# A Perceiver layer on eight cores: when the weight pieces of self-attention are split into high and low parts

## The chip, the cores and the metric

The kernel runs on all eight cores of one Trainium2 chip. Each core holds 4 of the 32 batch elements (256 tokens of 256 features) and runs the same program on its own data; the cores do not exchange anything. The time is the device time of the slowest core, in microseconds. A core has five engines with instruction queues of their own: TensorE (PE; its weight loads are shown as PEld), VectorE (DVE), ScalarE (ACT), GpSimd (POOL) and SyncE (SP), which issues most transfers. TensorE's clock is granted in two levels, 1.2 and 2.4 GHz; the profile gives the granted clock as a share of the full one.

## The reference, cut to what matters

```python
x = x + xattn(layernorm(x), ctx)        # 16 query heads, 4 key/value heads, head size 128, RMS norm, rope, causal + context keys
x = x + selective_scan(layernorm(x))    # 16 states
x = x + ffn(layernorm(x))
# ffn(x): h = rmsnorm(x) * ln1_w; 16-head causal self-attention with wq, wk, wv, wo; residual
#         h = rmsnorm(.) * ln2_w; router over 16 experts, the best 6 of them; shared expert; residual
```

Each sequence has 64 tokens and 128 context tokens. All weights and data are 32-bit floats. The four stages run one behind the other: cross-attention, selective scan, self-attention, mixture of experts.

## The kernel before, in words

The matrix products are split: a 32-bit weight or operand is rounded to a high part, what is left is its low part, and a product is three matrix products, high by high, high by low, low by high (`product`, line 126).

The weights come as 53 pieces, through a ring of 12 slots: pieces 0 to 11 belong to cross-attention, 12 to 27 to self-attention (for each pair of heads one piece with the query and key weights, `qk_piece`, and one with the value and output weights, `vo_piece`), 28 to 52 to the mixture of experts. Each piece of the first two kinds is 128 x 1024 numbers, the others are 128 x 768. A piece is split in two steps: ScalarE rounds it (`Weights.round`, line 110), and VectorE or GpSimd subtracts the high part from it (`Weights.rest`, line 115). The pieces in `POOL_RESTS` are subtracted by GpSimd, the others by VectorE. `Weights.ready` counts the subtractions of each engine, and TensorE waits for that count before it uses a piece. SyncE issues the loads, each as soon as TensorE has read the piece that had the slot before.

The order of each engine's instructions is written out by hand. Cross-attention is eight steps (`run(s)`, s = 0 to 7), each for one group of four query heads and one tile of 128 tokens. In each step ScalarE takes the exponentials, normalises them (line 438), rounds the pieces of `XA_SPLITS[s][0]`, copies the transposed probabilities PT0 (line 458) and the queries, then the output (line 470), and rounds the pieces of `XA_SPLITS[s][1]`. VectorE subtracts the pieces of the first list ahead of its copy PT1 (line 594); GpSimd those of the second list at the end of its step. TensorE transposes the probabilities (line 790), turns the queries of the next step (line 761) into the bank that PT0 was copied from, multiplies with the values (lines 800 and 801), turns the keys (line 768) into the bank that PT1 was copied from, and computes the scores of the next step (line 781). In steps 0 to 5 it also projects queries, context and keys for two steps ahead. In steps 6 and 7 it has inputs of the scan to prepare instead (`first`, with GpSimd's root on line 191, VectorE's normalisation on line 195 and TensorE's turn on line 200).

Each stage begins when all engines have come to the end of the stage before. At the start of self-attention VectorE computes moments and then the normalised tokens `xn` (line 1238), which TensorE transposes; then `X2`, the input of the residual at the end of the stage (line 1241); then the low part of the transposed tokens (line 1245), whose high part ScalarE makes on line 1185. TensorE begins the first projection when that low part is there. On ScalarE the roundings of pieces 18, 19 and 20 stand ahead of line 1185, that of 21 stands ahead of the first exponentials. On GpSimd the subtractions of 18, 19 and 20 stand behind the roots for the normalisation, that of 21 stands behind the normalisation of head 0 (line 1291). In head h, from 1 to 12, ScalarE rounds piece 21 + h between exponentials and the copy of the keys (line 1169), and GpSimd subtracts it behind the normalisation of head h + 1. The qk piece of heads h + 2 and h + 3 and the value piece of the same heads are first used in head h, for even h. So pieces 18 and 19 are first used in head 4, 20 and 21 in head 6, and so on.

Of the kernel before, what the change touches and what calls it, by code (L numbers as in the profile page):

```python
# [42 lines left out]
HEADS = 16  # L43
# [230 lines left out]
XA_LAST = {g: max(s for s, (group, _) in enumerate(XA_ORDER) if group == g) for g in range(NG)}  # L274
TILE0_LAST = max(s for s, (_, t) in enumerate(XA_ORDER) if t == 0)

XA_SPLITS = [([4], [5]), ([6, 7], [8]), ([9], [10]), ([11], [12]), ([13], [14]), ([15], [16]), ([], [17]), ([], [])]
SA_START = [18, 19, 20, 21]
SA_SPLITS = {h: 22 + h - 1 for h in range(1, HEADS - 3)}
UNITS_AHEAD = max(SA_SPLITS.values()) + 1 - ME_FIRST  # L280
ME_SPLITS = list(range(ME_FIRST + UNITS_AHEAD, PIECES))
POOL_RESTS = {j for _, by_pool in XA_SPLITS for j in by_pool} | {*SA_START, *SA_SPLITS.values()}


def cross_attention(nc, X, xd, d, w, tables, first):
# [6 lines left out]
    with ExitStack() as ctx:  # L292
# [95 lines left out]
        def _(act):  # L388
# [56 lines left out]
            def run(s):  # L445
# [3 lines left out]
                normalise(s, 1)  # L449
                for j in XA_SPLITS[s][0]:  # L450
                    w.round(act, j)
# [645 lines left out]
def self_attention(nc, X, X2, d, w, tables):  # L1097
# [5 lines left out]
    with ExitStack() as ctx:  # L1103
# [60 lines left out]
        @block.scalar  # L1164
        def _(act):
            def k_copy(h):
                bank, n = j_use["k", h]
                act.wait_ge(J_full[bank], n + 1)
                act.activation(KT[h % 2][:], J[bank][:, 0:TOKENS], ACT.Copy).then_inc(J_read[bank], 1)

            def exps(h):
                act.wait_ge(nmax_full, h + 1)
                if h >= 2:
                    act.wait_ge(T_full, h - 1)
                for t in range(NT):
                    last = act.activation(PR[h % 2][:, t, :], S[h % 2][:, t * P:(t + 1) * P], ACT.Exp, bias=nmax[h % 2][:, t:t + 1],  # L1176
                                          accum_out=rsum[h % 2][:, t:t + 1])
                last.then_inc(exp_full, 1)

            for j in SA_START[:-1]:  # L1180
                w.round(act, j)
            bank, n = j_use["x"]
            act.wait_ge(J_full[bank], n + 1)
            for c in range(KD):
                last = act.activation(HT[:, HI, c, :], J[bank][:, c * TOKENS:(c + 1) * TOKENS], ACT.Identity, scale=ln1[:, c:c + 1])
            last.then_inc(ht_hi, 1)
            k_copy(0)
            w.round(act, SA_START[-1])
            exps(0)
            k_copy(1)  # L1190
            for h in range(HEADS):
                if h + 1 < HEADS:
                    exps(h + 1)
                if h in SA_SPLITS:
                    w.round(act, SA_SPLITS[h])
                if h + 2 < HEADS:
                    k_copy(h + 2)
                act.wait_ge(pv_done, h + 1)
                if h >= OT_RING:
                    act.wait_ge(wo_done, h - OT_RING + 1)  # L1200
                act.activation(OT[h % OT_RING][:, HI], PO[:, 0:TOKENS], ACT.Copy).then_inc(ot_hi, 1)
# [72 lines left out]
        def _(pool):  # L1274
# [9 lines left out]
            pool.tensor_tensor(rstd[:], mv[:, :, 1], ln_eps[:], ALU.add).then_inc(var_full, 1)  # L1284
            pool.wait_ge(var_full, 3)
            pool.tensor_tensor(rstd[:], rstd[:], mhalf[:], ALU.pow).then_inc(rstd_full, 1)
            for j in SA_START[:-1]:
                w.rest(pool, j)
            for h in range(HEADS):
                pool.wait_ge(rinv_full, h + 1)  # L1290
                pool.tensor_tensor(PR[h % 2][:], PR[h % 2][:], rinv[h % 2][:, :, None].broadcast_to([P, NT, P]), ALU.mult).then_inc(pr_full, 1)  # L1291
                if h == 0:
                    w.rest(pool, SA_START[-1])
                if h - 1 in SA_SPLITS:
                    w.rest(pool, SA_SPLITS[h - 1])

# [429 lines left out]
```

## Time and profile before

| | us |
|---|---|
| median of 3 runs (lowest to highest) | 319.71 (319.69 to 320.06) |
| the profiled execution | 319.55 |
| span of its slowest core, core 4 | 317.8 |
| spans of the other cores | 311.6 to 316.5 |

The profile is of one execution, and its rows are those of core 4 unless another core is named. A timeline row gives the start from the span's beginning, the duration, engine, line, operation, output and input, and how many instructions it merges; in brackets stands how long the engine had been idle and what ended that. Durations of merged rows run from the first start to the last end. The times of a stage are read on that scale: cross-attention ends at about 122 us, the scan at about 169 us, self-attention at about 250 us.

### The profile page before, as it was taken

Reading aid. Unit: us, or ns where it says so; the run is one execution under the profiler, and the core shown is the slowest. Engines: PE = TensorE matmul, PEld = TensorE weight load, DVE = VectorE, ACT = ScalarE, POOL = GpSimd, SP = SyncE. Lnnn points to the kernel's source line nnn. Section 1 sums busy time; section 2 is a strip of 40 time slices with the busy share of each in tenths; the row PEclk is TensorE's granted clock in tenths of the full one; section 3 lists DMA queues with packets and bytes.
Section 4 is the critical chain, followed back from the end, with each engine's and each line's share of the span. In section 5 each row is a group of like instructions: output and inputs, shape, how many; then the busy total and the mean of one; then the engine's idle time right before and its main releaser. Section 6 shows DMA issues by size and latency. Waiting matters only on the chain. (4 is left out here: it accounts for less than half of the span.)

```text
span 317.8 us, 5574 instructions; the slowest of 8 cores (311.6 to 317.8 us)
## 1 busy us (share of the span) xinstructions
PE 264.2 (83%) x1922; PEld 242.4 (76%) x1922; DVE 196.5 (62%) x428; ACT 176.2 (55%) x542; POOL 168.9 (53%) x187
## 2 busy tenths in 40 slices
PE   5429897989999795857865599999999789999995
PEld 4318686878788684646654599999998689999994
DVE  3468767767767348997986444444444355677772
ACT  3253867867876486738504135565554257565631
POOL 3067776976876422545555547576553105343432
PEclk9957999999999799585559799999999999999999
DMA  6898452341143022000000020332232504654001
GB/s 163 195 331 294 74 167 75 115 148 55 66 143 122 1 68 68 0 2 0 0 0 3 0 68 1 132 119 101 99 98 86 167 0 150 184 168 150 2 0 35
DMA packets 11708, 28.98 MB, mean 91 GB/s; under 512 B 2368, under 2 KB 4672, under 8 KB 11456
## 3 DMA queue, kind: packets, MB, share of 16 engines
q1 hardware_dynamic: 10848, 26.16, 26.1%
q0 software_dynamic: 688, 2.39, 3.0%
q8 instruction: 16, 0.26, 0.4%
q14 instruction: 12, 0.10, 0.1%
q10 hardware_dynamic: 144, 0.07, 0.1%
HBM read 29.13 MB, written 0.26 MB: 93 GB/s over the span
## 5 line engine op out<-in xcount | busy, mean ns | idle before, releaser
L110 ACT ACTIVATE w_high<-w_raw 128x1024 fp32r<-128x1024 f32 (+1 forms) x53 | 49.9, 950 | 19.8 <-PEq L889 10.3
L115 POOL TENSOR_TENSOR w_low<-w_raw,w_high 128x1024 fp32r<-128x1024 f32 (+1 forms) x23 | 51.4, 2236 | 10.9 <-ACT w_high L110 10.4
L1554 POOL TENSOR_TENSOR me_HH<-me_hw,me_HH 128x256 fp32r<-128x256 f32 x25 | 22.2, 886 | 37.9 <-ACT me_HH L1456 37.7
L115 DVE TENSOR_TENSOR w_low<-w_raw,w_high 128x768 fp32r<-128x768 f32 (+1 forms) x30 | 37.7, 1258 | 6.4 <-ACT w_high L110 6.3
L126 PE MATMUL sa_J<-sa_HT,w_high 128*128 128x256 f32 x128 | 25.8, 299 | 4.5 <-DVE sa_HT L1245 4.5
L126 PE MATMUL xa_J<-w_high,xa_XT 128*128 128x512 f32 (+1 forms) x64 | 21.4, 387 | 9.2 <-ACT xa_sq L399 4.4
L126 PEld LDWEIGHTS sa_J<-sa_HT,w_high 128*128 128x128 f32 x128 | 20.4, 197 | 4.7 <-DVE sa_HT L1245 4.7
L948 ACT ACTIVATE ss_decay<-si_dt,A 128x126 f32<-128x126 f32 x64 | 19.5, 387 | 7.5 <-POOL si_dt L263 4.7
L1070 PE MATMUL ss_Y<-ident,ss_cs 128*128 128x128 f32 x64 | 17.2, 425 | 7.4 <-POOL ss_cs L1037 7.4
L1037 POOL TENSOR_TENSOR ss_cs<-ss_cy 128x256 f32<-128x256 f32 x14 | 14.4, 1030 | 16.2 <-DVE ss_cy L984 16.2
L997 DVE TENSOR_TENSOR_SCAN ss_state<-ss_decay,ss_bx 128x512 f32<-128x512 f32 x16 | 21.6, 1352 | 2.1 <-POOL ss_bx L1026 2.1
L1291 POOL TENSOR_TENSOR sa_PR<-sa_PR,sa_rinv 128x256 f32<-128x256 f32 x16 | 9.8, 615 | 24.4 <-DVE sa_rinv L1222 24.4
L126 PE MATMUL me_ACC<-w_high,me_HH 128*128 128x256 f32 x100 | 22.4, 287 | 0.2
L1070 PEld LDWEIGHTS ss_Y<-ident,ss_cs 128*128 128x128 f32 x64 | 13.5, 299 | 10.3 <-POOL ss_cs L1037 10.2
L126 PEld LDWEIGHTS xa_J<-w_high,xa_XT 128*128 128x128 f32 x64 | 12.5, 205 | 11.5 <-ACT xa_sq L399 4.6
L1456 ACT ACTIVATE me_HH<-me_hw 128x256 fp32r<-128x256 f32 x25 | 10.4, 416 | 18.8 <-DVE me_hw L1521 18.4
L399 ACT ACTIVATE xa_sq<-xa_J 128x128 f32<-128x128 f32 x56 | 14.8, 296 | 8.2 <-DVE xa_t L530 6.4
L126 PE MATMUL me_G<-me_HT,w_high 128*128 128x256 f32 x100 | 19.0, 284 | 0.4 <-issue 0.4
L1176 ACT ACTIVATE sa_PR<-sa_S,sa_nmax 128x128 f32<-128x128 f32 x32 | 11.5, 363 | 13.6 <-DVE sa_nmax L1217 13.6
L126 PE MATMUL me_U<-me_HT,w_high 128*128 128x256 f32 x100 | 18.9, 282 | 0.0
L1521 DVE TENSOR_TENSOR me_hw<-me_C,me_hu 128x256 f32<-128x256 f32 x22 | 9.3, 425 | 15.1 <-PE me_C L1583 15.0
L126 PE MATMUL sa_J<-sa_HT,w_low 128*128 128x256 f32 x64 | 18.7, 291 | 0.0
(240 smaller groups left out, 879.8 us busy)
## 6 DMA issues: line engine op xcount, KB each, us to landing
w_raw<-w_attn_dram SPq DMA_DIRECT2D x28, 512.0 KB, 4.3
w_raw<-w_moe_dram SPq DMA_DIRECT2D x25, 384.0 KB, 3.4
sel_e<-sel_e_dram POOLq DMA_DIRECT2D x1, 1408.0 KB, 6.4
sel_bc<-sel_bc_dram POOLq DMA_DIRECT2D x1, 768.0 KB, 7.5
xa_ctx_raw<-ctxT_dram SPq DMA_DIRECT2D x2, 256.0 KB, 10.1
X<-x_dram SPq DMA_DIRECT2D x2, 128.0 KB, 8.2
out_dram<-X SPq DMA_DIRECT2D x1, 256.0 KB, 2.2
w_x<-xproj_dram SPq DMA_DIRECT2D x1, 160.0 KB, 11.8
```

The lines of the kernel that those rows point to most:

```text
L110: act.activation(self.part(HI, j), self.raw(j), ACT.Copy).then_inc(self.rounded, 1)
L115: engine.tensor_tensor(self.part(LO, j), self.raw(j), self.part(HI, j), ALU.subtract).then_inc(self.ready(j)[0], 1)
L126: last = pe.matmul(out, lhs(a), rhs(b), start=start and (a, b) == THREE[0], stop=stop and (a, b) == THREE[-1], **kw)
L399: return act.activation(sq[:, head, :], src, ACT.Square, scale=HD ** -0.5, accum_out=ss[s % 2][:, head, :])
L948: last = act.activation(decay[q % DECAY_RING][:, m, :, 1:], inputs[t].dt[:, half, :].rearrange("p (b l) -> p b l", l=LEN)[:, :, 1:], ACT.E ...
L997: dve.tensor_tensor_scan(state[q % RING][:].rearrange("p m t -> p (m t)"), decay[q % DECAY_RING][:].rearrange("p m b l -> p (m b l)"), bx[ ...
L1037: pool.tensor_tensor(cs[q % RING][:], cy[q % RING][:, 0:2, :], cy[q % RING][:, 2:4, :], ALU.add).then_inc(cs_full, 1)
L1070: mm = pe.matmul(Y[:, t, half, :], cs[q % RING][:, m, :], ident[:], start=False, stop=q % PER_HALF == PER_HALF - 1 and m == 1, skip_group_ ...
L1176: last = act.activation(PR[h % 2][:, t, :], S[h % 2][:, t * P:(t + 1) * P], ACT.Exp, bias=nmax[h % 2][:, t:t + 1], accum_out=rsum[h % 2][: ...
L1291: pool.tensor_tensor(PR[h % 2][:], PR[h % 2][:], rinv[h % 2][:, :, None].broadcast_to([P, NT, P]), ALU.mult).then_inc(pr_full, 1)
L1456: act.activation(HH[i % 2][:, HI], hw[i % 2][:], ACT.Copy).then_inc(hh_hi, 1)
L1554: pool.tensor_tensor(HH[i % 2][:, LO], hw[i % 2][:], HH[i % 2][:, HI], ALU.subtract).then_inc(hh_full, 1)
```

## The change

Piece 17 is split earlier within step 6 of cross-attention, by ScalarE and VectorE in place of ScalarE and GpSimd; piece 18 takes its old place at the end of that step. Nothing is split ahead of the first head of self-attention; pieces 19 to 33 are split one per head, in heads 0 to 14 (the subtraction, as before, in the head behind). The loads, the pieces left for the mixture of experts (34 to 52) and the computation are the same.

```diff
-XA_SPLITS = [([4], [5]), ([6, 7], [8]), ([9], [10]), ([11], [12]), ([13], [14]), ([15], [16]), ([], [17]), ([], [])]
-SA_START = [18, 19, 20, 21]
-SA_SPLITS = {h: 22 + h - 1 for h in range(1, HEADS - 3)}
+XA_SPLITS = [([4], [5]), ([6, 7], [8]), ([9], [10]), ([11], [12]), ([13], [14]), ([15], [16]), ([17], [18]), ([], [])]
+SA_SPLITS = {h: 19 + h for h in range(HEADS - 1)}
 UNITS_AHEAD = max(SA_SPLITS.values()) + 1 - ME_FIRST
 ME_SPLITS = list(range(ME_FIRST + UNITS_AHEAD, PIECES))
-POOL_RESTS = {j for _, by_pool in XA_SPLITS for j in by_pool} | {*SA_START, *SA_SPLITS.values()}
+POOL_RESTS = {j for _, by_pool in XA_SPLITS for j in by_pool} | set(SA_SPLITS.values())
...
-            for j in SA_START[:-1]:
-                w.round(act, j)
             bank, n = j_use["x"]
             act.wait_ge(J_full[bank], n + 1)
...
             k_copy(0)
-            w.round(act, SA_START[-1])
             exps(0)
...
-            for j in SA_START[:-1]:
-                w.rest(pool, j)
             for h in range(HEADS):
                 pool.wait_ge(rinv_full, h + 1)
...
-                if h == 0:
-                    w.rest(pool, SA_START[-1])
                 if h - 1 in SA_SPLITS:
                     w.rest(pool, SA_SPLITS[h - 1])
```

## Rows read from the trace of the kernel before

**Rows 1.** The cores: span and mean granted clock

```profile
core 4: 317.8 us, clock 0.914
```

**Rows 2.** TensorE's waits, 122 to 250 us: total, times, longest

```profile
PE ss_Y L1070 <- POOL ss_cs L1037: 7.4, 11, 1.4
PE sa_J L126 <- DVE sa_HT L1245: 4.5, 1, 4.5
```

**Rows 3.** Stretches: length, busy time by engine, granted clock, DMA share, GB/s

```profile
core 4: us, PE busy (x) PEld busy (x) DVE busy (x) ACT busy (x) POOL busy (x), PEclk, DMA share, GB/s
90.00:94.00 4.00, 3.86 (x25) 3.26 (x25) 2.76 (x12) 3.11 (x12) 3.44 (x5) 1.00 0.74 262
...
106.65:110.00 3.35, 3.35 (x12) 2.89 (x13) 1.01 (x2) 0.60 (x1) 0.55 (x1) 0.50 0.00 0
...
173.50:178.00 4.50, 0.00 (x0) 0.00 (x1) 4.45 (x4) 0.00 (x0) 4.50 (x3) 1.00 0.00 0
178.00:181.50 3.50, 3.50 (x17) 3.50 (x18) 0.42 (x1) 0.79 (x2) 1.38 (x1) 0.55 0.00 0
184.60:242.50 57.90, 56.84 (x490) 56.57 (x489) 25.93 (x78) 31.28 (x96) 36.56 (x28) 1.00 0.25 85
```

**Rows 4.** Timeline of the start of self-attention

```profile
172.32 7.06 POOL L115 TENSOR_TENSOR w_low<-w_raw,w_high 128x1024 fp32r<-128x1024 f32 x3
172.39 4.77 DVE L1241 TENSOR_SCALAR X<-X,sa_mv,sa_rstd 128x256 f32<-128x256 f32 x2 [0.28 <-POOL sa_rstd L1286]
...
172.64 0.84 ACT L1185 ACTIVATE sa_HT<-sa_J,ln 128x256 fp32r<-128x256 f32 x2 [0.57 <-PE sa_J L1341]
177.08 0.86 DVE L1245 SCALAR_TENSOR_TENSOR sa_HT<-sa_J,ln,sa_HT 128x256 fp32r<-128x256 f32 x2
...
178.00 0.54 PE L126 MATMUL sa_J<-sa_HT,w_high 128*128 128x256 f32 x2 [4.51 <-DVE sa_HT L1245]
```

**Rows 5.** VectorE's groups by shape, 160 to 200 us: busy, mean ns, idle before

```profile
L1241 DVE TENSOR_SCALAR X<-X,sa_mv,sa_rstd 128x256 f32<-128x256 f32 x2 | 4.8, 2424 | 0.3 <-POOL sa_rstd L1286 0.3
...
L1238 DVE TENSOR_SCALAR sa_xn<-X,sa_mv,sa_rr 128x256 f32<-128x256 f32 x2 | 0.7, 409 | 1.2 <-POOL sa_rr L1283 1.2
```

**Rows 6.** Timeline of cross-attention's step 6

```profile
105.17 1.34 PE L790 MATMUL xa_T<-ident,xa_PR 128*128 128x128 f32 x8 [1.51 <-ACT xa_PR L438]
105.87 0.60 ACT L458 ACTIVATE xa_PT<-xa_T 128x512 f32<-128x512 f32 x1
106.56 0.69 DVE L594 COPY xa_PT<-xa_T 128x512 f32<-128x512 f32 x1 [0.92 <-PE xa_T L790]
106.61 1.06 PE L761 MATMUL xa_T<-ident,xa_qn 128*128 128x128 f32 x4
106.67 0.55 POOL L191 TENSOR_TENSOR si_rstd<-si_rstd,si_mhalf 128x1 f32<-128x1 f32 x1
...
109.17 0.63 PE L768 MATMUL xa_T<-ident,xa_qn 128*128 128x128 f32 x2
...
111.22 0.60 ACT L470 ACTIVATE xa_OT<-xa_PO 128x512 fp32r<-128x512 f32 x1 [2.92 <-PE xa_PO L801]
```

**Rows 7.** Timeline of ScalarE in head 1, of GpSimd at the end of self-attention

```profile
191.58 1.05 ACT L110 ACTIVATE w_high<-w_raw 128x1024 fp32r<-128x1024 f32 x1
192.53 0.38 ACT L1169 ACTIVATE sa_KT<-sa_J 128x256 f32<-128x256 f32 x1
...
238.53 1.83 POOL L115 TENSOR_TENSOR w_low<-w_raw,w_high 128x768 fp32r<-128x768 f32 x1 [0.88 <-ACT w_high L110]
...
250.54 0.10 POOL L1541 MEMSET me_eps<- 128x2 f32 x1 [4.62 <-POOLq L1103]
```

**Rows 8.** Timeline of VectorE's subtractions in cross-attention, the shortest kind and the longest

```profile
22.41 1.23 DVE L115 TENSOR_TENSOR w_low<-w_raw,w_high 128x1024 fp32r<-128x1024 f32 x1
...
61.24 2.67 DVE L115 TENSOR_TENSOR w_low<-w_raw,w_high 128x1024 fp32r<-128x1024 f32 x1 [0.36 <-ACT w_high L110]
```

**Rows 9.** Timeline of step 6 on core 1

```profile
101.63 1.34 PE L790 MATMUL xa_T<-ident,xa_PR 128*128 128x128 f32 x8 [1.51 <-ACT xa_PR L438]
...
104.40 0.38 PE L768 MATMUL xa_T<-ident,xa_qn 128*128 128x128 f32 x2
...
106.01 0.60 ACT L470 ACTIVATE xa_OT<-xa_PO 128x512 fp32r<-128x512 f32 x1 [1.68 <-PE xa_PO L801]
```

## The prediction, made before the changed kernel ran

> **What bounds the kernel now.** First the view of the cores [rows 1]: the time is that of the slowest, core 4, whose span is 317.8 us. The profiled execution as a whole took 319.55 us, so 1.75 us lie around the span; the three runs have a median of 319.71 us, 0.16 us above the execution that I add up from. All cores run the same program, so I follow core 4.
>
> Second, the waits of TensorE from the scan to the end of self-attention [rows 2]. One wait stands out: 4.5 us, once, for VectorE's sa_HT on line 1245, the low part of the normalised tokens. The heads behind it are TensorE's own: from 184.6 to 242.5 us it is busy 56.84 of 57.90 us at full clock [rows 3]. So whatever ends that one wait earlier moves every head, and with them the end; whatever moves among the heads on other engines is hidden as long as TensorE stays that full.
>
> Third, the timeline of the start of self-attention [rows 4]. GpSimd's three low-part subtractions (pieces 18, 19, 20) run as one block from 172.32, 7.06 us long, 2.35 us each. VectorE's two instructions on line 1241 (they make X2, which nobody needs before the end of self-attention) start at 172.39 and take 4.77 us. The groups of VectorE's instructions by shape [rows 5] say how odd that is: the same operation on the same shape takes 409 ns on line 1238 and 2424 ns on line 1241. The 2424 ns are the length of one subtraction, and the second of the two ends at 177.16, where the second subtraction must end (172.32 + 2 x 2.35 = 177.02). I read this as VectorE's instruction standing until GpSimd's current one is through. Line 1245 is queued behind it and starts at 177.08, although its other input, ScalarE's high part on line 1185, was complete at 172.64 + 0.84 = 173.48.
>
> **The change part by part.** *The subtractions leave the start of self-attention.* Then line 1241 costs 2 x 0.41 = 0.82 us and ends at 173.21. Late next is ScalarE's high part at 173.48, whose own wait is for TensorE's transposes and not for the three roundings ahead of it. Line 1245 then starts at about 173.54 in place of 177.08: **-3.54 us** for the first projection. Above that the gain can't go, for the transposes stay where they are; it is nothing if line 1241 is slow for a reason of its own (a rival below).
>
> *The clock behind that wait.* TensorE stood idle from 173.5 to 178.0 us with the clock still granted in full; then, from 178.0 to 181.5, the granted clock averaged 0.55, mostly the 1.2 GHz level, while it was busy without a break [rows 3]. At 2.4 GHz these 3.5 us would have been 3.5 x 0.55 = 1.93 us. With a wait of 0.96 us in place of 4.5 us I take the whole difference, **-1.57 us**; the bounds are 0 (the fall comes all the same, from what the scan left) and 1.57.
>
> *Piece 17 moves forward within step 6, piece 18 takes its old place.* No transfer moves: the loads wait for TensorE alone and stand in SyncE's queue in the same order. Both pieces are there: from 90 to 94 us, 262 GB/s x 4 us = 1.05 MB are pieces 18 and 19, with 17 ahead of them in the queue [rows 3], and step 6's softmax begins after 102 us. At the end of step 6 rounding and subtraction of 18 cost what those of 17 did (ScalarE, then GpSimd), so nothing is added there.
>
> New is ScalarE's rounding of 17 ahead of its copy PT0 (line 458), and VectorE's subtraction ahead of its copy PT1 (line 594) [rows 6]. In steps 0 to 5 TensorE has projections to run meanwhile; step 6 has none left, and this cover is gone. Queued behind the rounding is PT0, at 105.87; TensorE's turn of the queries (line 761) needs the bank that PT0 empties and starts at 106.61, right at its end. A rounding delays what follows on ScalarE by 192.53 - 191.58 = 0.95 us [rows 7]. Everything up to the scores of step 7 and the end of cross-attention hangs on that turn in TensorE's order: **+0.95 us**, and I see no slack that would take it up.
>
> VectorE's part: rounding done at 106.87, subtraction then 1.23 us (as at 22.41) up to 2.67 us (as at 61.24, beside GpSimd's additions) [rows 8]. PT1 then ends between 108.8 and 110.3, the normalisation behind it 0.4 us later. TensorE wants PT1 for the turn of the keys, at 109.17 before and 110.1 after. On core 4 I take 1.5 us and **0**. Core 1, at full clock, comes to that turn 104.40 - 101.63 = 2.77 us after its first transposes, core 4 4.00 us after them [rows 6, 9]; so at full clock the turn is due at 108.9, and up to 1.4 us would show.
> Here a rule speaks against moving a subtraction to VectorE: the Trainium skill, SBUF — State Buffer, section "Who interferes with whom", says that a VectorE instruction with two SBUF inputs waits out a GpSimd instruction that reads SBUF. The short 1.23 us and the long 2.67 us agree with it. By that rule the price in step 6 is the 0.55 us root on line 191, begun at 106.67 [rows 6], so 1.23 + 0.35 us and nothing on the path; by the longest row it would be 2.67 us, still covered on core 4.
>
> *The clock in step 6.* From 106.65 to 110.0 us the granted clock was 0.50 already, and TensorE was busy for all of that stretch before it returned [rows 3]. Now 0.95 us of it will be idle, so the return may be late. What such a stretch costs can be read by comparing core 4 with core 1: first transposes to copy of the output 111.22 - 105.17 = 6.05 us against 106.01 - 101.63 = 4.38 us [rows 6, 9], a difference of 1.67 us. Bounds of what is added: -1.67 (the fall does not happen) to +1.67 (a second such stretch); I take **+0.9**, nearer to a second stretch than to none, for a busy TensorE ended the first.
>
> *One piece per head, 19 to 33 in heads 0 to 14.* Pieces 22 to 33 are split two heads later than before, 19 to 21 in heads 0 to 2. The tightest use is piece 19 in head 4, split in heads 0 and 1; pieces 26 and 27, split in heads 7 and 8, are used in head 12. So no projection waits. ScalarE's new roundings are in heads 0, 13 and 14. Heads 1 to 12 have had a rounding at the same place, and TensorE was busy 56.84 of 57.90 us with it [rows 3]. GpSimd's last subtraction, in head 15, is 1.83 us, against 4.62 us of idle time at the end of the block [rows 7]. If these covers fail, the cost is some tenths once. I take 0. The same number of pieces (34 to 52) stays for the mixture of experts: 0.
>
> **Sum.** -3.54 - 1.57 + 0.95 + 0.9 = -3.26 us: 319.55 becomes 316.3 for this execution, and with the 0.16 us **316.4 us** for the median.
>
> **The rivals.** *The clock after the start stays low.* The price of step 6 moves the start of self-attention against the clock's falls and rises, and the fall may meet the first projections after all. Then the 1.57 us aren't won: 319.7 - 1.7 = 318.0 us. Against it: the clock was still full from 173.5 to 178 us, with TensorE idle [rows 3], and it will now wait 0.96 us there.
> *VectorE is late in step 6.* If the subtraction of 17 is as long as 2.67 us and the low clock sets in only behind the turn of the keys, PT1 makes TensorE wait up to 1.4 us more: 317.8 us. Against it: GpSimd has only two short instructions then.
> *Line 1241 is slow for its own reason* (the write of X2, say), and the change does not do what it seems to do. Then 0 is won and step 6 still pays: 0.95 to 2.6 us, that is 320.7 to 322.3 us, slower. It decides as soon as the gain at line 1245 is below 0.95 us. Against it: both instructions have the length of the subtraction beside them, and line 1238 has the same shape.
> *Gain and price cancel*: a second low stretch in step 6 (+1.67) and a gain of about 2.6 us at the start give 319.7 us.
>
> **How the numbers follow.** Forecast with either outcome of the two clock terms near my values 0.70; clock stays low 0.12; VectorE late 0.10; cancels 0.03; line 1241 for its own reason 0.05. Less than 0.2% (0.64 us) can't be told from no change here. So faster 0.92, same 0.03, slower 0.05. The low end is the sum with no second stretch, 319.71 - 4.16 = 315.5, and some of the case that the first stretch goes too: 315.0. The high end is the rival at 318.0 with some more of a second stretch: 318.4.
>
> **What would show it.** Right: line 1241 at about 0.41 us each; TensorE's wait for line 1245 at about 1 us; the copy on line 458 in step 6 about 0.95 us after the last probability; no rounding or subtraction between the end of the scan and the first head; TensorE as full as before from head 0 to 15. Wrong: line 1241 still above 2 us; a wait of TensorE in a head for w_low; a granted clock of 0.5 through the first projections or through the scores of step 7.

## The result, and the profile after

| | before | after | ratio, 95% interval |
|---|---|---|---|
| first comparison: median (lowest to highest), 4 runs each | 319.70 (317.87 to 320.06) | 314.75 (314.41 to 315.95) | 0.9871 [0.9842, 0.9900] |
| the same two kernels later: 11 and 5 runs | 318.33 (317.85 to 320.12) | 314.34 (313.90 to 314.73) | 0.9863 [0.9838, 0.9887] |
| profiled execution | 319.55 | 314.69 | |
| span of its slowest core | 317.8 (core 4) | 312.9 (core 2) | |

The kernel became faster by 1.3 to 1.4%: the medians lie 4.95 us apart in the first comparison and 3.99 us in the later one. The first median, 314.75 us, lies 1.65 us below the forecast and 0.25 us below the range. One execution of a kernel told below, the one with ten unread products, took 349.63 us with four cores at a granted clock of 0.78 to 0.84, and it stands in no median and no ratio here.

The edit takes lines out of the file, so line 1241 of before is line 1237 of after, 1245 is 1241, 1238 is 1234, 1185 is 1182, and the lines of cross-attention are one lower. The cores come first, as in [rows 1]; columns are span and mean granted clock.

```profile
core 1: 310.3 us, clock 0.923
core 2: 312.9 us, clock 0.911
```

The waits of TensorE on core 2 from the scan to the heads (total, times, longest) answer to [rows 2]: the wait for the low part has gone from 4.5 to 0.9 us, and the scan's wait is what it was.

```profile
PE ss_Y L1069 <- POOL ss_cs L1036: 7.2, 10, 1.4
...
PE sa_J L126 <- DVE sa_HT L1241: 0.9, 1, 0.9
```

The timeline of core 2 where self-attention begins answers to [rows 4], and VectorE's groups by shape (busy, mean ns) to [rows 5].

```profile
172.41 0.73 DVE L1237 TENSOR_SCALAR X<-X,sa_mv,sa_rstd 128x256 f32<-128x256 f32 x2 [0.28 <-POOL sa_rstd L1282]
...
172.65 0.84 ACT L1182 ACTIVATE sa_HT<-sa_J,ln 128x256 fp32r<-128x256 f32 x2 [13.86 <-PE sa_J L1333]
173.53 0.88 DVE L1241 SCALAR_TENSOR_TENSOR sa_HT<-sa_J,ln,sa_HT 128x256 fp32r<-128x256 f32 x2 [0.39 <-ACT sa_HT L1182]
...
174.46 0.51 PE L126 MATMUL sa_J<-sa_HT,w_high 128*128 128x256 f32 x2 [0.95 <-DVE sa_HT L1241]
```

```profile
L1234 DVE TENSOR_SCALAR sa_xn<-X,sa_mv,sa_rr 128x256 f32<-128x256 f32 x2 | 0.7, 410 | 1.2 <-POOL sa_rr L1279 1.2
L1237 DVE TENSOR_SCALAR X<-X,sa_mv,sa_rstd 128x256 f32<-128x256 f32 x2 | 0.7, 409 | 0.3 <-POOL sa_rstd L1282 0.3
```

The two instructions that make X2 take 0.73 us in place of 4.77, 409 ns each, like their twins on line 1234. The low part now waits for ScalarE's high part, as the bracket says, and the first projection for the low part.

The stretches on core 2 (length, busy time by engine, granted clock, DMA share, GB/s) answer to [rows 3]: step 6 of cross-attention, the wait at the start, the first projections, the heads.

```profile
core 2: us, PE busy (x) PEld busy (x) DVE busy (x) ACT busy (x) POOL busy (x), PEclk, DMA share, GB/s
106.60:109.90 3.30, 3.30 (x14) 2.83 (x15) 1.78 (x4) 0.60 (x1) 0.00 (x0) 0.57 0.00 0
172.60:174.46 1.86, 0.91 (x10) 0.72 (x8) 1.42 (x4) 0.84 (x2) 0.00 (x0) 1.00 0.00 0
174.46:178.00 3.54, 3.54 (x30) 3.54 (x30) 0.73 (x2) 0.39 (x1) 0.00 (x0) 1.00 0.00 0
179.20:237.00 57.80, 56.73 (x488) 56.39 (x487) 26.08 (x78) 32.31 (x100) 37.14 (x27) 1.00 0.25 85
```

The first projections have the full clock where before they had 0.55 of it, and the heads are as full as they were. The low stretch of step 6 is there as before. Step 6 on core 2 answers to [rows 6] and the subtraction in it to [rows 8]; under it stands core 1, which had the full clock there, as the core of [rows 9] had.

```profile
104.38 1.35 PE L789 MATMUL xa_T<-ident,xa_PR 128*128 128x128 f32 x8 [1.51 <-ACT xa_PR L437]
...
104.91 1.06 ACT L110 ACTIVATE w_high<-w_raw 128x1024 fp32r<-128x1024 f32 x1
...
105.86 0.59 ACT L457 ACTIVATE xa_PT<-xa_T 128x512 f32<-128x512 f32 x1
105.88 0.55 POOL L191 TENSOR_TENSOR si_rstd<-si_rstd,si_mhalf 128x1 f32<-128x1 f32 x1
106.00 1.23 DVE L115 TENSOR_TENSOR w_low<-w_raw,w_high 128x1024 fp32r<-128x1024 f32 x1 [1.17 <-ACT w_high L110]
...
106.59 0.69 PE L760 MATMUL xa_T<-ident,xa_qn 128*128 128x128 f32 x4 [0.86 <-ACT xa_PT L457]
...
107.14 0.68 DVE L593 COPY xa_PT<-xa_T 128x512 f32<-128x512 f32 x1
...
108.79 0.64 PE L767 MATMUL xa_T<-ident,xa_qn 128*128 128x128 f32 x2
...
111.22 0.60 ACT L469 ACTIVATE xa_OT<-xa_PO 128x512 fp32r<-128x512 f32 x1 [3.30 <-PE xa_PO L800]
```

```profile
103.09 1.34 PE L789 MATMUL xa_T<-ident,xa_PR 128*128 128x128 f32 x8 [1.52 <-ACT xa_PR L437]
...
106.68 0.41 PE L767 MATMUL xa_T<-ident,xa_qn 128*128 128x128 f32 x2
...
108.32 0.60 ACT L469 ACTIVATE xa_OT<-xa_PO 128x512 fp32r<-128x512 f32 x1 [1.75 <-PE xa_PO L800]
```

From the first transposes to the output copy it is 6.84 us on core 2 and 5.23 on core 1, against 6.05 and 4.38 before. The rounding stands between, and it pushes PT0 back, then the turn of the queries, then the output.

The heads changed in one way that the averages hide. The waits of ScalarE between 170 and 250 us on core 2 of the kernel **before** were these:

```profile
ACT w_high L110 <- DMA w_raw<-w_attn_dram: 4.2, 2, 2.6
ACT w_high L110 <- DMA w_raw<-w_moe_dram: 2.3, 3, 0.9
```

Before, ScalarE waits so on all eight cores, 4.0 to 6.5 us in total; the longest single wait is 2.2 to 2.6 us on cores 2, 3 and 6 and 0.9 to 1.1 us on the others. After, it waits for no transfer there on any core.

To add up, each core was cut at the same marks: the first normalisation of step 6, the output copy of step 6, the first statistics of self-attention, the first and the second copy of values, the first normalised tokens of the mixture of experts. From the output copy of step 6 to the scan it is 11.27 us on every core of both kernels, and the scan is 46.64 us long.

| stretch, us | before: mean of 8 cores (range) | after | difference of the means |
|---|---|---|---|
| step 6: normalisation to output copy | 5.65 (5.24 on 6 cores, 6.91 on 2) | 7.04 (6.08 to 6.09 on 3, 7.56 to 7.69 on 5) | +1.39 |
| statistics to low part of the tokens | 7.95 | 4.56 (4.38 or 4.73) | -3.39 |
| low part to first values | 5.77 | 4.16 | -1.61 |
| second values to the mixture of experts | 63.71 (63.27 to 64.87) | 63.33 (63.30 to 63.36) | -0.38 |
| sum | | | -3.99 |

The sum of -3.99 us is also the difference of the later medians (318.33 - 314.34); that the two agree to the last digit is chance, since the medians are of the slowest core and the table is of the mean one. On the two slowest cores alone, core 4 of before and core 2 of after, it is +0.79 for step 6, -4.98 from the statistics to the first values, and +0.08 for the heads. The remaining 0.79 us of their distance is that core 2 came to step 6 earlier (103.52 against 104.31 us), which the change has no part in: within one execution the cores differ there by 3 to 7 us.

### The profile page after: what moved, and what is told of

It reads as the page before. It is cut to its first block and busy times, and to the rows that moved or that the text cites. A ratio compares the mean times of both kernels' runs of the same rounds, so it can differ in the third digit from the quotient of the medians.

```text
span 312.9 us, 5574 instructions; the slowest of 8 cores (308.1 to 312.9 us)
## 1 busy us (share of the span) xinstructions
PE 265.2 (85%) x1922; PEld 243.1 (78%) x1922; DVE 193.7 (62%) x429; ACT 175.3 (56%) x542; POOL 166.5 (53%) x186
## 5 line engine op out<-in xcount | busy, mean ns | idle before, releaser
L115 POOL TENSOR_TENSOR w_low<-w_raw,w_high 128x1024 fp32r<-128x1024 f32 (+1 forms) x22 | 49.1, 2232 | 7.6 <-ACT w_high L110 6.7
L115 DVE TENSOR_TENSOR w_low<-w_raw,w_high 128x768 fp32r<-128x768 f32 (+1 forms) x31 | 38.8, 1255 | 7.4 <-ACT w_high L110 7.4
L126 PE MATMUL sa_J<-sa_HT,w_high 128*128 128x256 f32 x128 | 24.9, 292 | 0.9 <-DVE sa_HT L1241 0.9
```

What stands on the lines that cost most here:

```text
L115: engine.tensor_tensor(self.part(LO, j), self.raw(j), self.part(HI, j), ALU.subtract).then_inc(self.ready(j)[0], 1)
L126: last = pe.matmul(out, lhs(a), rhs(b), start=start and (a, b) == THREE[0], stop=stop and (a, b) == THREE[-1], **kw)
```

## The experiments

The theory at this point: GpSimd's subtractions hold VectorE at the start of self-attention, one subtraction for each instruction of line 1241; the move into step 6 is a price of its own, by ScalarE's rounding; and the heads win something because pieces are rounded two heads later. The rivals: the roundings of ScalarE make the start late; X2 is slow for its own reason; step 6 costs the slowest core nothing. All ranges of the stages below are over the eight cores.

### One, two and three pieces put back at the start

The changed kernel with 19, then 19 and 20, then 19 to 21 split when self-attention begins, and the later pieces one per head in the heads that remain. The edit for one piece:

```diff
-SA_SPLITS = {h: 19 + h for h in range(HEADS - 1)}
+SA_START = [19]
+SA_SPLITS = {h: 20 + h for h in range(HEADS - 2)}
...
+            for j in SA_START:
+                w.round(act, j)
             bank, n = j_use["x"]
...
+            for j in SA_START:
+                w.rest(pool, j)
             for h in range(HEADS):
```

> The changed kernel with ONE piece (19) rounded and subtracted at the start of self-attention again; pieces 20 to 33 in heads 0 to 13. Times from the start of the stage on VectorE; the low part of the tokens (VectorE's last step before the first projection) began at 7.95 us with three subtractions there and begins at 4.4 to 4.7 us with none. Theory (VectorE stands until GpSimd's current subtraction is through): the first of the two instructions that make X2 takes about 2.4 us, the second 0.4 us, and the low part begins at about 5.9 us. Rival (the start is late in proportion to the work put there): both take the same, about 1.1 us, low part at about 5.6 us.

> The changed kernel with TWO pieces (19, 20) rounded and subtracted at the start of self-attention; 21 to 33 in heads 0 to 12. Theory (VectorE stands for one subtraction per instruction, and it has two instructions there): both take about 2.4 us, 4.8 us together, and the low part begins at 7.95 us, just as with three. Rival (proportion): low part at about 6.8 us.

> The step 6 part of the change alone: 17 and 18 split in step 6 as in the changed kernel, and again three pieces (19, 20, 21) at the start of self-attention, 22 to 33 in heads 0 to 11. Theory: low part at 7.95 us as before, the pair of instructions 4.8 us; from the first normalisation of the probabilities in step 6 to the copy of its output 6.1 us where the clock stays full (before 5.24) and about 7.6 us where it falls (before 6.9); in all 320.5 to 322 us against 319.7 before. Rival (step 6 is free and the start alone decides): 319.7 us.

Measured: 317.48, 320.88 and 351.58 us, one run each, beside 318.41 for the kernel before. X2 takes 2.75, 4.77 and 4.77 us in place of 0.73, and the low part starts 5.93, 7.95 and 7.95 us behind the statistics on all eight cores, within 0.02 us. With one piece, on core 3:

```profile
170.95 2.34 POOL L115 TENSOR_TENSOR w_low<-w_raw,w_high 128x1024 fp32r<-128x1024 f32 x1
...
171.02 2.75 DVE L1240 TENSOR_SCALAR X<-X,sa_mv,sa_rstd 128x256 f32<-128x256 f32 x2 [0.28 <-POOL sa_rstd L1285]
173.69 0.86 DVE L1244 SCALAR_TENSOR_TENSOR sa_HT<-sa_J,ln,sa_HT 128x256 fp32r<-128x256 f32 x2
```

With two, on core 5:

```profile
170.09 4.69 POOL L115 TENSOR_TENSOR w_low<-w_raw,w_high 128x1024 fp32r<-128x1024 f32 x2
...
170.16 4.77 DVE L1240 TENSOR_SCALAR X<-X,sa_mv,sa_rstd 128x256 f32<-128x256 f32 x2 [0.28 <-POOL sa_rstd L1285]
```

The 2.75 us are one subtraction and one undisturbed instruction (2.34 + 0.41); the 4.77 are two subtractions, and a third adds nothing, since line 1241 has two instructions only. X2 being slow for its own reason is excluded.

The clock behind the wait follows the same series. From the low part to the first values the eight cores take 4.15 to 4.17 us in the changed kernel, with no subtraction. With one, five cores take 4.13 to 4.16 and three 5.57 to 6.44, and with two or three all take 5.48 to 5.60 (5.44 to 6.28 in the kernel before). On core 1 of the kernel with one, the granted clock was 0.57 from 173.5 to 177.5 us.

With one piece, step 6 shows something that the profile of the changed kernel has not. On cores 1 and 5 the output copy came 8.67 to 8.68 us behind the first normalisation, where other cores at the low clock take 7.43 to 7.69: the low stretch was about twice as long, as core 1 shows.

```profile
core 1: us, PE busy (x) PEld busy (x) DVE busy (x) ACT busy (x) POOL busy (x), PEclk, DMA share, GB/s
103.00:109.00 6.00, 6.00 (x21) 5.17 (x21) 2.04 (x4) 1.07 (x2) 0.00 (x0) 0.50 0.00 0
```

The time of the third kernel was far off what was expected. Its start and its step 6 are as foretold; what went wrong is the heads, 93 to 97 us from the second values to the mixture of experts in place of 63.3. It rounds piece 22 + h in head h, one head earlier than the kernel before did. The waits of its ScalarE between 180 and 250 us on core 2, two of its roundings, and the longest wait of SyncE between 170 and 270 us:

```profile
ACT w_high L110 <- DMA w_raw<-w_attn_dram: 11.6, 2, 5.9
...
ACT w_high L110 <- DMA w_raw<-w_moe_dram: 8.2, 2, 4.2
```

```profile
203.57 1.06 ACT L110 ACTIVATE w_high<-w_raw 128x1024 fp32r<-128x1024 f32 x1 [5.71 <-DMA w_raw<-w_attn_dram]
...
220.39 1.06 ACT L110 ACTIVATE w_high<-w_raw 128x1024 fp32r<-128x1024 f32 x1 [5.87 <-DMA w_raw<-w_attn_dram]
```

```profile
SPq L106 <- PE sa_ACC L126: 74.1, 5, 16.1
```

A load waits until TensorE has read the piece that had the slot, as SyncE's row shows, and ScalarE, standing at the rounding, can't make the keys and exponentials that TensorE needs to go on. So there is a series: rounding piece 22 + h in head h gives 93 to 97 us; 21 + h (the kernel before, the kernel with two pieces here) 63.3 to 66.8; 20 + h and 19 + h 63.3 to 63.4 on every core. The kernel before stood right at the edge, and the change moved away from it.

### The roundings alone put back

The changed kernel; ScalarE rounds 19, 20 and 21 at the start, GpSimd subtracts them in heads 1 to 3 as in the changed kernel.

```diff
+            for j in (19, 20, 21):
+                w.round(act, j)
             bank, n = j_use["x"]
...
-                if h in SA_SPLITS:
+                if h in SA_SPLITS and h > 2:
                     w.round(act, SA_SPLITS[h])
```

> The changed kernel, but ScalarE rounds pieces 19, 20 and 21 at the start of self-attention as in the kernel before, and not in heads 0 to 2; GpSimd's subtractions stay in the heads. Theory (GpSimd's subtractions alone make VectorE late): X2's pair 0.74 us, low part at 4.4 to 4.7 us, in all about 314.8 us like the changed kernel. Rival (ScalarE's roundings ahead of the high part make it late as well): low part 1 us or more later, in all 316 us or more.

Measured: 315.18 us (one run), low part at 4.38 to 4.73 us, X2 0.73 us in all. On core 6:

```profile
169.63 2.95 ACT L110 ACTIVATE w_high<-w_raw 128x1024 fp32r<-128x1024 f32 x3 [10.35 <-PEq L888]
...
172.91 0.74 DVE L1239 TENSOR_SCALAR X<-X,sa_mv,sa_rstd 128x256 f32<-128x256 f32 x2 [0.28 <-POOL sa_rstd L1284]
...
173.51 0.84 ACT L1184 ACTIVATE sa_HT<-sa_J,ln 128x256 fp32r<-128x256 f32 x2 [0.93 <-PE sa_J L1335]
```

ScalarE's roundings cost the start nothing: they end before the transposes arrive. The heads took 62.91 us in place of 63.33, with heads 0 to 2 free of a rounding. In step 6 two cores, 5 and 6, had the longer low stretch here (8.67 us).

### The kernel before, X2 made later

All splits stay where they were; only the two instructions of line 1241 move behind the others of VectorE's head 1.

```diff
-            dve.wait_ge(rstd_full, 1)
-            for t in range(NT):
-                dve.tensor_scalar(X2[:, t, :], X[:, t, :], mv[:, t, 0:1], rstd[:, t:t + 1], ALU.subtract, ALU.mult)
...
+                if h == 1:
+                    dve.wait_ge(rstd_full, 1)
+                    for t in range(NT):
+                        dve.tensor_scalar(X2[:, t, :], X[:, t, :], mv[:, t, 0:1], rstd[:, t:t + 1], ALU.subtract, ALU.mult)
```

> The kernel before with one edit: VectorE makes X2 in head 1 and not ahead of the low part; all pieces are split where they were, three subtractions on GpSimd at the start of self-attention included. Theory (VectorE was late only because the two X2 instructions stood behind those subtractions): low part at 4.4 to 4.75 us from the start of the stage as in the changed kernel, the first projections at full clock, step 6 as before; gain of about 5 us for a core, so about 315 us or a little under the changed kernel. Rival (X2 is slow for a reason of its own, or the work at the start slows the stage in another way): X2's pair still near 4.8 us wherever it stands, or the low part near 7.95 us; in all 317 us or more.

Measured: 313.42 us (312.63 to 313.99, 5 runs), ratio 0.9831 [0.9805, 0.9856]. On core 4:

```profile
169.58 7.03 POOL L115 TENSOR_TENSOR w_low<-w_raw,w_high 128x1024 fp32r<-128x1024 f32 x3
...
170.25 0.84 ACT L1185 ACTIVATE sa_HT<-sa_J,ln 128x256 fp32r<-128x256 f32 x2 [0.92 <-PE sa_J L1342]
...
171.12 0.88 DVE L1242 SCALAR_TENSOR_TENSOR sa_HT<-sa_J,ln,sa_HT 128x256 fp32r<-128x256 f32 x2 [1.76 <-ACT sa_HT L1185]
```

GpSimd's block is as long as before, and it now harms nobody: the low part starts at 4.36 to 4.73 us, and X2 costs 1.01 us in head 1. Moving two instructions that nobody waits for is worth no less than the whole change to the splits. The heads took 63.25 to 65.70 us: with the start earlier, ScalarE's roundings stood waiting longer for their loads, 6.4 us a core between 170 and 250 us in place of 4.9.

### Step 6 put back, the heads one piece behind

The changed kernel with step 6 as before and 18 to 32 in heads 0 to 14, so 33 is left to the mixture of experts.

```diff
-XA_SPLITS = [..., ([15], [16]), ([17], [18]), ([], [])]
-SA_SPLITS = {h: 19 + h for h in range(HEADS - 1)}
+XA_SPLITS = [..., ([15], [16]), ([], [17]), ([], [])]
+SA_SPLITS = {h: 18 + h for h in range(HEADS - 1)}
```

> The self-attention part of the change without the step 6 part: piece 17 at the end of step 6 as in the kernel before, 18 to 32 one per head in heads 0 to 14, piece 33 left to the mixture of experts. Theory: start of self-attention as in the changed kernel (low part 4.4 to 4.75 us), step 6 as before (5.24 us to the output's copy, 6.9 us where the clock falls, and it falls on fewer cores): 0.7 to 1.5 us under the changed kernel, 313.3 to 314.1 us. Rival (step 6 had slack, or piece 33 is late for the mixture): the same as the changed kernel or slower.

Measured: 332.17 us, ratio 1.0428 [1.0402, 1.0454]. This was a miss in the time, and a hit in the stages that it was made for: output copy at 5.24 us on seven cores and 6.91 on one, start at 4.36 to 4.73. The loss is behind them: from the first normalised tokens of the mixture of experts to the end it is 85.0 to 85.5 us in place of 65.1. TensorE's longest wait on core 0 between 240 and 325 us:

```profile
PE me_G L126 <- DVE w_low L115: 15.4, 20, 0.8
```

With one piece less ahead, VectorE's subtractions in the mixture of experts come up to 0.8 us late, for 20 pieces, 15.4 us of the loss; the changed kernel has no such wait on any core. So of the pieces done ahead not one could be spared.

### Unread products ahead of step 6

The kernel just told, and ten products on TensorE, into a bank that nobody reads, ahead of step 6's first transposes.

```diff
+                if s == TILE0_LAST + 1:
+                    keep_warm(pe, J[refill(pe, j_use['scan1'], J_act, J_dve)], ident, 10)
                 p_turn(s, 0)
```

> As no_step6, and TensorE runs ten more products whose result nobody reads in step 6, ahead of the transposes, where it waits some 1.5 us for the probabilities. Theory (the wait in step 6 is what lets the clock fall on some cores, at 1.67 us each): no core falls in step 6, all take 5.2 to 5.3 us from the first normalisation to the output's copy, and the slowest core gains up to 1.67 us: 312 to 313.5 us. Rival (the fall comes from elsewhere): as no_step6.

Measured: 332.66 us (median of 5 runs), ratio 1.0441 [1.0412, 1.0470], the same loss in the mixture of experts. In step 6 the output copy is at 5.72 to 5.75 us on all eight cores: no core has the low stretch any more, and ten products are 0.49 us more than TensorE has idle there.

### Only the rounding of 17 left early

The changed kernel; ScalarE rounds 17 in the middle of step 6, but GpSimd subtracts it, at the end of the step.

```diff
-POOL_RESTS = {j for _, by_pool in XA_SPLITS for j in by_pool} | set(SA_SPLITS.values())
+POOL_RESTS = {j for _, by_pool in XA_SPLITS for j in by_pool} | {17, *SA_SPLITS.values()}
...
-                    w.rest(dve, j)
+                    if j != 17:
+                        w.rest(dve, j)
...
-                for j in XA_SPLITS[s][1]:
+                for j in [*([17] if s == 6 else []), *XA_SPLITS[s][1]]:
```

> The changed kernel with ScalarE's rounding of piece 17 left in the middle of step 6 and its low part moved back from VectorE to GpSimd, at the end of step 6 ahead of 18's. It tells which half of the moved split the step pays for. My theory: the rounding, which stands ahead of ScalarE's copy of the transposed weights, so the first transposed weights come 2.3 and the output copy 6.08 us behind the first normalisation at a full clock, as with both halves. Rival: VectorE's subtraction, and the output copy is back at 5.24. The start of self-attention as in the changed kernel (4.4 to 4.8), unless the two subtractions of GpSimd run into the statistics there.

Measured: 316.69 us (one run), PT0 at 2.33 us as in the changed kernel, and the start of self-attention at 4.38 to 4.73. So the delay of PT0 is the rounding's. The output copy was neither at 6.08 nor at 5.24 but at 6.84, and 7.5 to 7.7 at a low clock. Core 1 shows why:

```profile
103.25 2.36 POOL L115 TENSOR_TENSOR w_low<-w_raw,w_high 128x1024 fp32r<-128x1024 f32 x1
103.32 2.44 DVE L195 TENSOR_SCALAR si_xn<-X,si_mv,si_rstd 128x256 f32<-128x256 f32 x1
...
105.68 0.55 DVE L556 COPY xa_KT<-xa_T 128x384 f32<-128x384 f32 x1
...
107.22 0.60 ACT L469 ACTIVATE xa_OT<-xa_PO 128x512 fp32r<-128x512 f32 x1 [2.50 <-PE xa_PO L801]
```

The same stall at another place: line 195, 0.41 us in the changed kernel, begins 0.07 us behind GpSimd's subtraction and ends 0.15 us behind its end. On VectorE the subtraction takes 1.23 us and holds nobody, so of the two places the change chose the cheaper at full clock (6.08 against 6.84); at the low clock the two come out alike (7.56 to 7.69 against 7.52 to 7.70).

### Step 6 put back, nothing lost behind it

The changed kernel with step 6 as before. Piece 18 goes where 21 was: rounded ahead of head 0's exponentials, subtracted behind head 0's normalisation; 19 to 33 stay in heads 0 to 14.

```diff
-XA_SPLITS = [..., ([15], [16]), ([17], [18]), ([], [])]
+XA_SPLITS = [..., ([15], [16]), ([], [17]), ([], [])]
...
             k_copy(0)
+            w.round(act, 18)
             exps(0)
...
+                if h == 0:
+                    w.rest(pool, 18)
                 if h - 1 in SA_SPLITS:
```

> The changed kernel with the two pieces of step 6 put back as before (17's low part on GpSimd at the end of step 6), 19 to 33 still one per head in heads 0 to 14, and the piece left over, 18, rounded between the copy of head 0's keys and its exponentials and subtracted by GpSimd behind head 0's normaliser, where 21 stood before. My theory: step 6 is a price by itself, paid on every core. Output copy 5.24 us behind the first normalisation of step 6 at a full clock (6.08 in the changed kernel), 6.9 on the one or two cores with a low clock; the start as in the changed kernel (second half of the attention input 0.73 us in total, low part 4.4 to 4.7 behind the statistics); the first MoE input as far behind the second values as now (63.3 us); 312.9 to 313.5 us, 0.9 to 1.4 below the changed kernel. Rival: the slowest core of the changed kernel hides step 6's price in the chance of its start, and the time is that of the changed kernel, 314.2 to 314.6. Second rival: a piece more in head 0 is late for somebody, which shows as a wait of TensorE in head 0 or 1 and 64 us or more.

Measured: 312.37 us (311.50 to 313.13, 5 runs), ratio 0.9798 [0.9772, 0.9825]; before 318.26. The output copy is at 5.24 us on five cores and 6.9 on three, the start at 4.37 to 4.73, the heads at 63.31 to 63.35. The stages came as expected, but with the low clock on three cores in place of one or two, and the time is 0.5 us below the range expected. Step 6 is a price by itself: 0.9863 against 0.9798, about 2.0 us between the medians, and no run of the one is as fast as any of the other (313.9 the fastest of the changed kernel in that comparison, 313.13 the slowest here), on different chips whose medians for the kernel before are 318.33 and 318.26.

### The changed kernel once more

> The changed kernel once more, beside the three on the same chip: about 314.8 us, step 6 falls on some of the cores.

Measured: 314.34 us, as in the first table. Five cores of eight had the low stretch again.

### Roundings early, subtractions late, step 6 as before

As the kernel with step 6 put back, but ScalarE rounds 18, 19 and 20 at the start and 21 ahead of head 0's exponentials; GpSimd subtracts one piece per head from head 0 on.

```diff
+            for j in (18, 19, 20):
+                w.round(act, j)
             bank, n = j_use["x"]
...
             k_copy(0)
+            w.round(act, 21)
             exps(0)
...
-                if h in SA_SPLITS:
+                if h in SA_SPLITS and h > 2:
                     w.round(act, SA_SPLITS[h])
```

> As the kernel with step 6 put back, but ScalarE rounds 18, 19 and 20 when self-attention begins and 21 between the copy of head 0's keys and its exponentials, as before the change; heads 3 to 14 round one piece each; GpSimd still subtracts nothing at the start and one piece per head in heads 0 to 15. My theory: the stall of the start belongs to GpSimd's subtractions alone, so the start stays at 4.4 to 4.7 us (second half of the attention input 0.73), and heads 0 to 2 without a rounding take 0.42 us less, as a run that rounded early showed: 62.9 us from the second values to the first MoE input, 312.5 to 313.1 us. Rival: ScalarE's roundings at the start delay the high part, and the start takes 5.5 us or more, 314 us or more.

Measured: 311.74 us (310.86 to 312.89, 6 runs), ratio 0.9786 [0.9756, 0.9817], the fastest of all and 0.8 us below the range expected. The start is at 4.38 to 4.74 us with 0.73 for X2, the heads take 62.89 to 62.92. Against the kernel with step 6 put back it is 0.6 us between the medians, with overlapping intervals; the 0.42 us of the heads are read from the stages.

### The same, with six unread products ahead of step 6

> The same, and six products that nobody reads on TensorE ahead of step 6's first transposes. My theory: the clock falls in step 6 because TensorE has nothing to do before them; filled, no core shows a low stretch there, and six products are done before the weights are there, so the output copy comes 5.24 to 5.4 us behind the first normalisation on all eight cores (ten products gave 5.72 to 5.75). Since only one core or two pay the low stretch, and the slowest core is mostly another, the time falls by 0 to 0.5: 312.2 to 313.0. Rival: the low clock has another cause in step 6, six are too few, and one to six cores still take 6.9.

The edit is that of the ten products, with 6 in place of 10. Measured: 311.94 us (311.13 to 313.04, 6 runs), ratio 0.9791 [0.9765, 0.9817]: no difference from the kernel without them. The output copy is at 5.24 us on all eight cores. On core 1, all of step 6:

```profile
core 1: us, PE busy (x) PEld busy (x) DVE busy (x) ACT busy (x) POOL busy (x), PEclk, DMA share, GB/s
100.00:112.00 12.00, 11.70 (x86) 10.81 (x85) 7.11 (x20) 8.37 (x23) 5.77 (x9) 1.00 0.13 44
```

Six products fill the idle time and cost nothing. Without them one core of eight had the low stretch, and that core was not the one that set the time.

## Why the forecast was right about the start, wrong about the heads and too high in its time

**The subtractions leave the start (-3.54): right.** -3.57 us on the slowest cores (7.95 to 4.38), -3.39 on the mean core. The series of 0, 1, 2 and 3 subtractions, the roundings alone, and X2 moved alone agree that GpSimd's subtractions hold line 1241 and nothing else does. The rule of the Trainium skill, SBUF — State Buffer, section "Who interferes with whom", that the loser of the shared pair stands for the whole instruction of the other, agrees: 2.34 us and 2.75 - 0.41, 2.36 us and 2.44.

**The clock behind that wait (-1.57): right.** Low part to first values went from 5.77 to 4.16 us on the mean core, -1.61, and from 5.58 to 4.17 on the slowest cores, -1.41. The first projections have a granted clock of 1.00, so the rival of a clock that stays low fell. That the start stands at one of two values, 4.38 or 4.73, is a low clock in the four transposes ahead of it: they took 0.76 us on core 2, with a granted clock of 1.00, and 1.11 on core 1, with 0.50.

**The rounding ahead of PT0 (+0.95): right, somewhat less.** PT0 came 0.78 us later and the output copy 0.84 at full clock.

**VectorE's subtraction of 17 (0): right.** 1.23 us, PT1 done by 107.82 us on core 2, and the turn of the keys at 108.79. GpSimd's root on line 191 ran beside it, from 105.88 to 106.43 us on core 2; the subtraction began all the same 0.03 us behind the end of its rounding and was no longer than its shortest kind, on all eight cores. By the Trainium skill, SBUF — State Buffer, section "Who interferes with whom", a VectorE instruction with two SBUF inputs contends with a GpSimd instruction that reads SBUF, and the forecast reckoned with 0.35 us for the root by that rule. Here the measurement differs from it and decides: the 0.35 us were not paid. The rival of a late VectorE fell. At full clock it shows by some hundredths: PT0 to output 3.75 us in place of 3.69.

**The clock in step 6 (+0.9): the step that failed in size.** A second stretch was feared behind the first. The profile of the changed kernel has none: on a core with the low stretch, PT0 to output copy took 5.36 us before (6.91 - 1.55) and at most 5.36 after (7.69 - 2.33). It is rare, not impossible: four cores of the variants, two with one piece at the start and two with the roundings alone, took 6.34 us (8.67 - 2.33). What the change does in the main is to put more cores into the same stretch: 8 of 40 cores with step 6 as before, over the five kernels that have it so, and 37 of 56 with the rounding in it, over seven profiles; 0 of 16 with unread products. On the mean core that is 1.39 - 0.84 = 0.55 us; on the two slowest cores, which both had it, 0. The forecast did not say what makes the clock fall. With step 6 as before, filling the 1.5 us that TensorE waits ahead of the first transposes removed the stretch on all 16 cores, so that wait has a part in the fall, as far as 0 of 16 beside 8 of 40 can show it. That the further 0.87 us of idle time behind the transposes makes the fall more frequent is read from the counts; no run filled that gap.

**The heads (0): the step that failed in kind.** I looked at whether a rounding two heads later comes too late for its user, and not at whether it had come too early for its load. Core 4, which I followed, loses nothing by that, though its ScalarE waits 4.1 us for transfers there; cores 2, 3 and 6 lost 0.9 to 1.6 us, -0.38 on the mean core. The row that would have told it is ScalarE's longest wait for a transfer in the heads of the other cores, given above. What it is worth on the time can be read from the kernel with X2 moved alone, which keeps the early roundings (313.42 us), and the one with step 6 put back, which doesn't (312.37): about 1 us, with intervals that overlap. Heads 0, 13 and 14, with a rounding more, cost less than 0.1 us together (63.30 to 63.36 us after, 63.27 to 63.29 before on the five cores that lost nothing). Heads 0 to 2 without one save 0.42 us; why these three and not those cost time, no run tells.

**The sum.** Forecast -3.26; the stages of the mean core give -3.99. The difference of -0.73 is made of +0.11 at the start (-5.00 in place of -5.11), -0.46 in step 6 (1.39 in place of 1.85) and -0.38 in the heads. The rest of the 1.65 us lies in the base: the first runs of the kernel before were at 319.7, the later ones at a median of 318.3. The three runs that the forecast was hung on lay within 0.37 us; the fourth, at 317.87, showed that the kernel before scatters by 2.2 us, and the low end didn't allow for that.

**Still open.** Step 6's price is 1.39 us on the mean core of one profiled execution and 2.0 us between medians of different chips; the two agree within their intervals, and no run tells how much of the rest is the slowest core having the low stretch more often than the mean one.

## What to carry to other kernels

When an instruction takes several times what its twin takes, look at what GpSimd runs beside it: the remedy may be to move the victim, two instructions that nobody waits for, rather than the work that holds it. Before work is moved later or earlier, read from all cores whether its inputs arrive just in time, not from the slowest core alone; a margin of one head was the difference between 63 to 67 and 93 to 97 us. Where the clock falls in only some executions, a term for it is a share of cores, to be counted over many cores, and not one stretch more or less.

## What the runs showed of the hardware that was not expected

GpSimd with three subtractions in a row does not keep VectorE out for all three: two instructions of 0.41 us got through one after each, 4.77 us for the two whether two or three subtractions were queued. So the price of a VectorE instruction beside such a block is one GpSimd instruction, not the block. The forecast had read this from one row; the series of pieces confirms it.

The low part, which reads one input from the products' bank and one from SBUF, was not held: 0.88 us in the middle of GpSimd's block of 7.03 us, as without it. This agrees with the Trainium skill, SBUF — State Buffer, section "Who interferes with whom", by which an instruction of VectorE with at most one SBUF input, outside the fast modes of two ports, does not contend. X2 has one SBUF tensor too, and its instructions were held, 2.42 us each. By the same section `tensor_scalar` can enter such a mode; no run here shows in which mode it ran, since its 409 ns undisturbed are not far below the 478 ns of one instruction of the low part on the same shape.

GpSimd's root on one number per partition did not hold VectorE's subtraction of two SBUF inputs: 1.23 us with 0.43 us of the root beside its first part, on all 16 cores of the two profiles of the changed kernel.
